# Row order of the stacked Q and K loads, and the place where the experts' slots are zeroed

### What does this kernel compute?

```python
x = norm(x + attention(x))         # causal, 16 heads of 16, rotary positions
x = norm(x + channel_mix(x))       # receptance, squared ReLU
x = norm(x + axis_attention(x))    # over the batch axis (8 long), relative keys
x = norm(x + experts(x))           # 64 experts, top 8, capacity 128, plus a shared MLP

# experts: tokens are scattered into zeroed slots
buf = zeros((E, CAPACITY + 1, H)).at[e_flat, slot].set(x[tok])
```

### What does the change do?

In the causal attention, stack row r of Q and K moves from partitions 16r to 16r + 15 to partitions r, r + 6, ..., r + 90. Both operands are reordered alike and a matmul sums over the partitions. The zeroing leaves this phase (eight issues of 8 KB a partition on ScalarE's queue) and enters `axis0` (32 issues of 2 KB a partition on SyncE's queue, behind its first two loads and the bias rows; waited for at that phase's end).

```diff
@@ phase_attention
             def load(s, b, g):
                 for r in range(PAIRS):
-                    rows = slice(r * D, (r + 1) * D)
+                    rows = slice(r, KROWS, PAIRS)
                     sp.dma_start(Q[s.slot][rows, :, :], q_src[0, s.n, SPLIT_Q[r]]).then_inc(stack_in[s.slot], 16)
                     sp.dma_start(K[s.slot][rows, :, :], q_src[1, s.n, SPLIT_K[r]]).then_inc(stack_in[s.slot], 16)
...
-            pool.memset(zeros[:, :], 0.0).then_inc(preset, 1)
-
...
-            act.wait_ge(preset, 6)
-            for part in slots_x.rearrange("(k p r) c -> k p (r c)", k=8, p=P):
-                act.dma_start(part, zeros[:, :]).then_inc(zeros_out, 16)
+            act.wait_ge(preset, 5)
             steps(act, body)
             outputs(last, 1)
-            act.wait_ge(zeros_out, 16 * 8)
@@ phase_axis0
+        zeros = m.sb("zeros", [P, HALF])
...
             load(Half(0, 0))
             load(Half(0, 1))
+            empty = slots_x.rearrange("(k p r) c -> k p (r c)", p=P, r=HALF // C)
...
+            sp.wait_ge(preset, 7)
+            for part in empty:
+                sp.dma_start(part, zeros[:, :]).then_inc(zeros_out, 16)
...
+            sp.wait_ge(zeros_out, 16 * (E * CAP * C // (P * HALF)))
...
-            pool.wait_ge(preset, 6)
+            pool.memset(zeros[:, :], 0.0).then_inc(preset, 1)
+            pool.wait_ge(preset, 7)
```

More of the change, by code:

```diff
@@ L354, in uses, with phase_attention @@
         return self.lap + self.k // self.LAP
-def phase_attention(nc, q_parts, v_aug, c_identb, c_mask_q, y_heads, inv_d, slots_x):
+def phase_attention(nc, q_parts, v_aug, c_identb, c_mask_q, y_heads, inv_d):
     STEPS = B * G
     SRC = PAIRS * 2 + 1
+    SPLIT_Q = [0, 0, 0, 1, 1, 2]
+    SPLIT_K = [0, 1, 2, 0, 1, 0]
     q_src = q_parts.rearrange("kind b ch (hf j d) s t -> kind (b ch hf) s d j t", hf=2, j=HG, d=D)
     v_src = v_aug.rearrange("b p kt (g e) -> b g p kt e", g=G)
-    SPLIT_Q = [0, 0, 0, 1, 1, 2]
-    SPLIT_K = [0, 1, 2, 0, 1, 0]
     ORDER = [(0, 0), (0, 2), (0, 3), (0, 1), (1, 0), (1, 5), (1, 6), (1, 7), (1, 4), (1, 1), (1, 2), (1, 3)]
@@ L482, in phase_attention @@
         ps_ring = m.ps("ps_ring", [P, RINGS, HALF])
-        zeros = m.sb("zeros", [P, E * CAP * C // P // 8])
-        zeros_out = m.sem("zeros_out")
         const_in = m.sem("const_in")
@@ L585, in _ @@
             pool.wait_ge(preset, 4)
-            pool.memset(zeros[:, :], 0.0).then_inc(preset, 1)
             pool.memset(idle[:, :], 0.0).then_inc(preset, 1)
-            pool.wait_ge(preset, 6)
+            pool.wait_ge(preset, 5)
             zero = pool.to_reg(0.0)
@@ L672, in _ @@
                 ring(use, use % RINGS, kind, x, s)
-            pe.wait_ge(preset, 6)
+            pe.wait_ge(preset, 5)
             def body(s, first, more):
@@ L1100, in _, with phase_axis0 @@
             halves(dve, B, body)
-def phase_axis0(nc, x_mid, w_in, b_in, rel, w_out, b_out, c_ident, x_att):
+def phase_axis0(nc, x_mid, w_in, b_in, rel, w_out, b_out, c_ident, x_att, slots_x):
     xs = x_mid.rearrange("(t w p) c -> w p t c", t=S1, p=P)
@@ L1180, in phase_axis0 @@
         own_set = m.sem("own_set")
+        zeros = m.sb("zeros", [P, HALF])
+        zeros_out = m.sem("zeros_out")
         split_set, rows_in = m.sem("split_set"), m.sem("rows_in")
@@ L2508, in attention_mixer_axis_attention_experts @@
     phase_qkv(nc, x, w_attn, b_attn, c_ident, c_cos, c_sin, q_parts, v_aug)
-    phase_attention(nc, q_parts, v_aug, c_identb, c_mask_q, y_heads, inv_d, slots_x)
+    phase_attention(nc, q_parts, v_aug, c_identb, c_mask_q, y_heads, inv_d)
     phase_mix(nc, x, y_heads, w_proj, b_proj, w_r, w_k, w_v, mu_r, mu_k, c_ident, x_mid)
-    phase_axis0(nc, x_mid, w_in, b_in, rel, w_out, b_out, c_ident, x_att)
+    phase_axis0(nc, x_mid, w_in, b_in, rel, w_out, b_out, c_ident, x_att, slots_x)
     phase_route(nc, x_att, gate_w, shared_gate_w, shared_gate_up, shared_down, c_ident, c_before, c_expert, slots_x, base, slot_d, weight_d)
```

### What did one profiled run look like?

One profiled execution on the slowest core, in us unless ns is written; L12 is line 12 of the kernel. 1 busy time (PEld: TensorE's weight loads), 2 busy tenths in 40 slices (PEclk: granted clock), 3 DMA queues, 4 the chain that ended last, 5 costly groups with the idle time before them and its releaser, 6 DMA issues. The chain is left out here.

```text
span 3340.6 us, 47934 instructions
## 1 busy us (share of the span) xinstructions
PE 2486.6 (74%) x13282; PEld 1398.0 (42%) x13304; DVE 2299.3 (69%) x3855; ACT 1197.0 (36%) x2079; POOL 1720.7 (52%) x2154
## 2 busy tenths in 40 slices
PE   7885798989999998768876666666438777489644
PEld 4553343333333333246653433333215554465332
DVE  6775687777777777335652999999978999223535
ACT  2332265556556555635542222222111111241113
POOL 6776133333333333323320699999952777337772
PEclk9897699999999999979997888888658888798777
DMA  4455865656556565122211000000013422785214
GB/s 147 158 182 152 184 98 86 94 87 97 89 92 92 88 94 87 38 86 83 84 60 60 0 26 26 30 32 14 13 36 98 129 79 62 260 311 153 62 53 151
DMA packets 283455, 315.08 MB, mean 94 GB/s; under 512 B 56210, under 2 KB 233991, under 8 KB 280196
## 3 DMA queue, kind: packets, MB, share of 16 engines
q1 hardware_dynamic: 260868, 270.39, 34.5%
q0 software_dynamic: 21248, 33.95, 3.3%
q10 hardware_dynamic: 1152, 8.39, 0.6%
HBM read 213.68 MB, written 122.69 MB: 101 GB/s over the span
## 5 line engine op out<-in xcount | busy, mean ns | idle before, releaser
L736 DVE TENSOR_REDUCE att_neg<-att_ps_ring 128x1 f32<-128x512 f32 (+3 forms) x1216 | 748.1, 656 | 289.6 <-PE att_ps_ring L635 253.2
L702 ACT ACTIVATE att_probs<-att_ps_t 128x1024 f32<-128x1024 f32 (+3 forms) x768 | 583.3, 808 | 454.5 <-PE att_ps_t L652 449.7
L632 PE MATMUL att_ps_ring<-att_K,att_Q 96*128 96x512 bf16 (+3 forms) x1536 | 464.5, 345 | 43.0 <-DMA att_V<-v_aug 41.2
L652 PE MATMUL att_ps_t<-att_Q,att_K 99*128 99x512 bf16 (+3 forms) x1536 | 367.0, 335 | 82.2 <-DMA att_Q<-att_neg_rows 77.2
L666 PE MATMUL att_ps_o<-att_probs,att_V 128*32 128x512 f32 (+3 forms) x3072 | 340.9, 516 | 1.7 <-POOL att_probs L609 0.9
L608 POOL TENSOR_TENSOR att_beat<-att_idle 128x1 f32<-128x1 f32 x512 | 99.7, 195 | 427.1 <-ACT att_probs L702 426.2
L632 PEld LDWEIGHTS att_ps_ring<-att_K,att_Q 96*128 96x128 bf16 x1536 | 148.7, 100 | 364.3 <-DVE att_neg L736 218.7
L1339 PE MATMUL ax_ps_in<-ax_wi,ax_xT 128*128 128x512 f32 (+2 forms) x768 | 272.2, 485 | 17.3 <-ACT ax_xT L1399 11.1
L1263 POOL TENSOR_TENSOR ax_pv<-ax_v,ax_pr 128x2048 f32<-128x2048 f32 x60 | 271.9, 4531 | 1.2 <-POOL ax_pr L1285 0.3
L1470 DVE TENSOR_TENSOR ax_prod<-ax_qkd 128x2048 f32<-128x2048 f32 x64 | 226.5, 3550 | 30.9 <-ACT ax_qkd L1414 29.4
L597 POOL TENSOR_TENSOR att_y_sb<-att_o_sb,att_inv_wide 128x512 f32<-128x512 f32 x64 | 79.7, 1266 | 302.8 <-DMA att_inv_wide<-inv_d 302.8
(11 more groups left out here) (240 smaller groups left out, 4638.3 us busy)
## 6 DMA issues: line engine op xcount, KB each, us to landing
q_parts<-qkv_parts SPq DMA_DIRECT2D x64, 384.0 KB, 3.5
att_Q<-q_parts SPq DMA_DIRECT2D x192, 128.0 KB, 6.2
att_K<-q_parts SPq DMA_DIRECT2D x192, 128.0 KB, 6.8
v_aug<-qkv_va SPq DMA_DIRECT2D x16, 1024.0 KB, 6.6
att_V<-v_aug SPq DMA_DIRECT2D x32, 512.0 KB, 10.1
att_inv_wide<-inv_d SPq DMA_DIRECT2D x32, 512.0 KB
ex_wgu<-fn_expert_gate_up_w_dram SPq DMA_DIRECT2D x64, 256.0 KB, 3.9
qkv_xin<-in_L_attn_x_dram SPq DMA_DIRECT2D x16, 512.0 KB, 6.6
```

What stands on the lines that cost most here:

```text
L632: mm = pe.matmul(bank[:, at * w:(at + 1) * w], Q[s.slot][0:KROWS, j, i * P:(i + 1) * P], K[s.slot][0:KROWS, j, HALF * c:HALF * c + w], sta ...
L652: mm = pe.matmul(ps_t[:, hp, x, 0:w], K[s.slot][0:KROWS + SPLITS, j, kt * P:(kt + 1) * P], Q[s.slot][0:KROWS + SPLITS, j, q0:q0 + w], star ...
L702: act.activation(probs[:, a % BUFS, 2 * hp:2 * hp + 2, 0:w], ps_t[:, hp, :, 0:w], ACT.Exp, scale=SCALE).then_inc(exp_done, 1)
L736: dve.tensor_reduce(neg[:, c, :].rearrange("p (j i) -> p j i", i=KT)[:, heads.start:heads.stop, i], bank[:, 0:len(heads) * w].rearrange("p ...
```

### How long did it take before?

| what | us |
|---|---|
| time, median of 3 runs (range) | 3342.66 (3339.25 to 3344.96) |
| profiled execution: time, span | 3342.0, 3340.6 |
| causal attention: first load issued, first matmul, first scores of step 0, last matmul issue | 320.98, 338.11, 386.19, 1405.16 |
| one step, mean: (1405.16 - 386.19) / 32 | 31.8 |
| busy in the whole span: TensorE, VectorE, GpSimd, ScalarE | 2486.6, 2299.3, 1720.7, 1197.0 |
| zeroing of the slots: eight issues of 1024 KB | issued 336.1 to 339.5 |
| median from issue to landing: Q load, K load, V load, `inv_d` store | 6.2, 6.8, 10.1, 9.5 |

### Faster or slower?

The kernel now needs 3.0% less time.

The changed kernel takes 3243.23 us, the median of 4 runs (3238.52 to 3250.72), against 3343.81 us for the kernel before beside it: a ratio of 0.9699, 95% interval 0.9681 to 0.9717, or about 100 us less. The forecast was 3235 us.

What follows compares the result with a forecast made beforehand. The prediction took each causal attention step to be held by one chain on SyncE's queue. Steps, head and moved zeroing summed as 3343 - 90 - 20 + 2, about 3235 us; 3180 to 3315 in 8 cases of 10, faster 0.91.

Steps and rivals of the forecast that it cites:

- Crowding, not reading: Causal attention's loads: full DMA engines at only 121 GB/s put down to each load's writes crowding on 16 neighbouring partitions.
- reading from memory: Rival: low rate belongs to reading the parts, no step changes, 32 new issues delay axis0; about 3352 us, slower 0.04.
- The chain: Causal attention, SyncE's queue: loads in flight delay reciprocals' store, broadcast and row maxima; TensorE's 28 waits total 77.2 us.
- 3 to 4.5 us saved before the reciprocals land: Each causal attention step: loads spread over 96 partitions run at about their issue pace, so reciprocals land that much sooner.
- The queue's issues stay: SyncE's queue in each causal attention step: time for issues, like the broadcast's own 9 us, was expected unchanged.
- TensorE's 27.3 us is not quite reached: Causal attention step: TensorE's own pace for 227 matmuls is 27.3 us; the chain stays above it.
- 28 to 29.5 us: Causal attention: length to which SyncE's chain falls per step, against 31.8 us a step before.
- The term of about 90 us for the steps: Causal attention: saving over 30 steps from the shorter chain, about 90 us, 110 at best.
- Idle time that costs twice: Causal attention steps: TensorE's clock falls after idle time; a stretch without such a wait ran at clock 1.00.
- The head: Start of causal attention, TensorE waits 41.2 us for loads: faster loads and no zeroing give back about 20 us.
- The attention over the batch: The phase that takes over the zeroing: its DMA system is idle, so 0 to 5 us lost.

### Why was the prediction right, and where its terms were off?

The main cause of the 100 us is the landing place of the Q and K loads. Written to 16 neighbouring partitions, a 128 KB load took 6.2 to 6.8 us at the median; written to every sixth partition it takes 2.7 us. With that row order alone, and the zeroing left where it was, the kernel took 3242.19 us, as with the whole change (3243.23); with the zeroing moved alone it took 3328.79, against 3342.86 for the kernel before beside both.

*Crowding, not reading.* The forecast took the low rate for a matter of where the loads land, and named reading from memory as the rival. The source addresses are the same in both kernels, and the loads are more than twice as fast; the rival falls. With the row order alone changed, even the number of the queue's packets stayed the same (260868), and their time fell from 34.5% to 27.4% of the 16 engines' span. With the old rows and no zeroing beside them the loads ran at 136 to 144 GB/s with full DMA engines. With every second of 32 partitions in place of every sixth of 96, the time was 3238.82 us and a load took 2.8 to 2.9 us, so what counts is not to put all 16 rows side by side. The Trainium skill, "SBUF — State Buffer", section "Door 1: The DMA port swizzle", gives 16 neighbouring partitions 4 of 16 ports (104 GB/s measured there) and 32 partitions 8 ports. The trace agrees: 121 GB/s in a stretch full of such loads and V's, and relief once a load reaches over 32 partitions. No trace here shows a port, so this account of the crowding is argued, not shown.

*The chain.* The forecast said that these loads cost time by holding up the small transfers behind them in SyncE's queue: the store of the reciprocals, the broadcast that waits for it, and the row maxima that TensorE needs at the head of a step. That was right as far as these runs go; a second queue for the small transfers was not tried. With the old row order and a quarter of the bytes a load, the store landed in 2.0 us in place of 9.5, TensorE's waits for the row maxima fell from 28 to one, and a step from 31.8 to 28.8 us. The forecast of 3 to 4.5 us saved before the reciprocals land was met: the store lands 5.4 us sooner after its issue (4.1 against 9.5 us), but is itself issued about 2.1 us later, which leaves some 3.3 us.

*"The queue's issues stay": wrong.* Each strided load takes SyncE 0.58 us to issue, where a contiguous one took 0.375 us; over the twelve such loads of a step that comes to about 2.5 us, against the 2.1 us just named.

*"TensorE's 27.3 us is not quite reached": wrong in what binds.* The forecast read a pace of 27.3 us a step from 40 us early in the loop, less than one and a half steps, and expected the queue's chain still to set the step at 28 to 29.5 us. The number came out there (29.3 us in the profiled execution of the whole change, 29.0 with the row order alone, 28.9 with every second partition), but mostly for another reason, so that part of the agreement is luck. Of the waits for the row maxima six are left, 7.2 us in all. The run with a quarter of the bytes, whose queue waited 6.7 us a step for VectorE, still took 28.8 us a step. The pace of the compute engines is some 1.5 us slower than the short stretch suggested. About 0.5 us of that are waits of TensorE at the turns of the four-step loop (five in 850 us, 14.0 us in all); the short stretch held no turn. What sets the rest within TensorE and VectorE was not tried. The term of about 90 us for the steps measured 79.3 us in the profiled execution of the whole change, 88.7 with the row order alone and 91.3 with every second partition: its size was right within what executions differ by.

*Idle time that costs twice.* Right in kind, small in size: of about 2.5 us saved a step, 1.8 us was idle time and 0.7 us went with the clock (0.95 to 0.98 over the loop). Before the change the granted clock was 1.00 ahead of one such wait, that of 2.31 us, and 0.50 behind it, and the first two matmuls behind it took 1.03 us, where two of the same size take 0.60 us without a wait:

```profile
505.00:507.00 2.00, 1.68 (x12) 0.37 (x11) 1.64 (x4) 1.25 (x2) 0.00 (x0) 1.00 0.26 101
508.98:512.00 3.02, 3.01 (x14) 1.25 (x14) 0.69 (x1) 1.58 (x2) 2.63 (x4) 0.50 0.12 26
```

This did not follow every wait: behind the next one, of 1.62 us, the clock stayed at 1.00.

*The head.* Forecast about 20 us, measured 16.1. Moving the zeroing alone saved 13.7 us there and the row order alone 14.1; each relieves the same full DMA engines, so the second adds only about 2 us (first scores at 372.1 us with the row order alone, 370.1 with both). That leaves the moved zeroing no gain in the whole that these runs can tell from none.

*The attention over the batch.* Forecast 0 to 5 us lost, measured 0.3: in a stretch where the DMA engines moved nothing before the change, the zeroing now moves 280 GB/s, and TensorE's busy time is what it was (24.82 against 24.17 us). That stretch, before and then after:

```profile
1785.00:1815.00 30.00, 24.17 (x83) 14.34 (x85) 3.74 (x4) 8.33 (x23) 2.16 (x1) 0.89 0.00 0
```

```profile
1690.00:1720.00 30.00, 24.82 (x86) 14.52 (x87) 3.74 (x4) 8.16 (x23) 2.46 (x1) 0.89 0.73 280
```

### What carries over to other kernels?

When DMA engines show as full at a low rate, look at which partitions each single transfer writes: where the order of a contraction's rows is free, interleave the sources so that each load reaches over 32 partitions or more. A prefetch that is early enough for its own data can still hold a step through what is queued behind it; look for a small transfer whose landing time goes with that of the loads ahead of it. And take an engine's own pace from many steps, or from a run that clears the suspected wait, not from one stretch.

### What did the runs show of the hardware that was not expected?

- A load with a partition step of six or of two takes longer to issue: 0.58 us against 0.375 us at the median for 128 KB in 64 runs of 2 KB. Twelve issues a step feel it, even where the transfers themselves are faster.
- With strided loads and the zeroing's writes together, the DMA engines moved 412 GB/s over 20 us, at a share of 1.01; the loads on neighbouring partitions with the same zeroing moved 319 at 1.04, and without it 136 at 1.11. At a share near 1 the rate was thus anything from 136 to 412 GB/s. The zeroing's bytes count in the higher two.
